# Two-layer convolution block: square roots and stores of the fractional planes before the end of the inverse transform, and output blocks at other steps

## The diff under test

Three things. The roots of the fractional planes are taken on ScalarE inside the inverse, behind plane 27, and the planes are stored in two halves, the fractional ones after the root and the Fourier ones after the last plane. The blocks of the last projection stand at other steps: three of them (0, 1, 2) in the mixes in place of two, one of these ahead of the wait for `gm`; seven in the inverse in place of eight, and most points one step later. The waits on the stores' semaphore count two stores per image.

```diff
--- before.py
+++ after.py
@@ -1088,10 +1088,9 @@
 
 
 
-        ON_MIXED = {0: 0, 2: 1}
-        ON_INVERSE = {1: 2, 5: 3, 9: 4, 13: 5, 17: 6, 21: 7, 25: 8, 29: 9}
-        ON_FORWARD = {3: 10, 8: 11, 13: 12, 18: 13, 23: 14, 28: 15}
-        ON_LAST = {n: k - 2 for n, k in ON_INVERSE.items()}
+        ON_INVERSE = {2: 3, 6: 4, 10: 5, 14: 6, 18: 7, 22: 8, 28: 9}
+        ON_FORWARD = {4: 10, 8: 11, 14: 12, 18: 13, 24: 14, 29: 15}
+        ON_LAST = {2: 0, 6: 1, 10: 2, 14: 3, 18: 4, 22: 5, 26: 6, 30: 7}
         LATER = 2
 
         def turns(forward, mixed, inverse, angles, eng):
@@ -1164,7 +1163,7 @@
 
                         sp.wait_ge(mix_mm, i * GROUPS + SEED)
                         sp.sem_inc(turn, 1)
-                        sp.wait_ge(cat_out, i * 16)
+                        sp.wait_ge(cat_out, i * 32 - 16)
                         sp.sem_inc(turn, 1)
                     for k in range(2):
                         sp.dma_start(gm[:, k, 0:FRAC], polar1[k].rearrange(by_block, k=8)).then_inc(gm_in, 16)
@@ -1174,9 +1173,13 @@
                     sp.dma_start(mp[0:P - 16, 17, 1:BOX + 1], rows[1:8, :, 0, BOX_AT:BOX_AT + BOX]).then_inc(gm_in, 16)
 
                 def store_cat(i):
+
                     sp.wait_ge(inv_a, i + (1 + SEED))
                     sp.sem_inc(turn, 1)
-                    sp.dma_start(cat[i].rearrange(by_row)[:, 16:48], po).then_inc(cat_out, 16)
+                    sp.dma_start(cat[i].rearrange(by_row)[:, 16:32], po[:, 0:16, :]).then_inc(cat_out, 16)
+                    sp.wait_ge(inv_v, i + (1 + SEED))
+                    sp.sem_inc(turn, 1)
+                    sp.dma_start(cat[i].rearrange(by_row)[:, 32:48], po[:, 16:32, :]).then_inc(cat_out, 16)
 
                 def regroup(i):
 
@@ -1217,7 +1220,7 @@
                 store_cat(nb - 2)
                 regroup(nb - 1)
                 store_cat(nb - 1)
-                sp.wait_ge(cat_out, nb * 16 + 16)
+                sp.wait_ge(cat_out, nb * 32 + 16)
 
             @block.gpsimd
             def _(pool):
@@ -1251,11 +1254,11 @@
                             pool.wait_ge(o_stored[(k + 3) % 4], m * (12 * BLOCKS) + 48 * ((k + 3) // 4))
                             pool.sem_inc(o_turn, 1)
                         if k + 3 == BLOCKS:
-                            pool.wait_ge(cat_out, m * 16 + 48)
+                            pool.wait_ge(cat_out, m * 32 + 80)
                             pool.sem_inc(o_turn, 1)
                         load_block(m + (k + 3) // BLOCKS, (k + 3) % BLOCKS, (k + 3) % 4)
 
-                pool.wait_ge(cat_out, 32)
+                pool.wait_ge(cat_out, 48)
                 pool.sem_inc(o_turn, 1)
                 for k in range(3):
                     load_block(0, k, k)
@@ -1361,6 +1364,8 @@
 
                 def mixed(i, early, m):
 
+                    if m is not None:
+                        block_first(m, 0)
                     pe.wait_ge(gm_in, i * 96 + (96 + 16))
                     q4 = FOUR // 4
 
@@ -1375,6 +1380,8 @@
 
                     for j in range(4):
                         group(j, [(11, gm[:, 1, j * 512:(j + 1) * 512])])
+                        if m is not None and j == 1:
+                            block_second(m, 0)
                     for j in range(4):
                         group(4 + j, [(12, gm[:, 1, FRAC + j * q4:FRAC + (j + 1) * q4])])
                     for j in range(4):
@@ -1382,13 +1389,16 @@
                     for j in range(4):
                         group(12 + j, [(9, gm[:, 0, j * 512:(j + 1) * 512])])
                     pe.wait_ge(mix_v, i * 5 + (1 + SEED))
+                    if m is not None:
+                        block_first(m, 1)
                     for j in range(4):
                         group(16 + j, [(tap, mp[:, 4 * j + tap // 3:4 * j + tap // 3 + 4, tap % 3:tap % 3 + BOX]) for tap in range(9)])
-                        if m is not None:
-                            if j in ON_MIXED:
-                                block_first(m, ON_MIXED[j])
-                            if j - 1 in ON_MIXED:
-                                block_second(m, ON_MIXED[j - 1])
+                        if m is not None and j == 0:
+                            block_second(m, 1)
+                        if m is not None and j == 1:
+                            block_first(m, 2)
+                        if m is not None and j == 2:
+                            block_second(m, 2)
                     for j in range(4):
                         pe.wait_ge(mix_v, i * 5 + (2 + j + SEED))
                         group(20 + j, [(10, gm[:, 0, j * 512:(j + 1) * 512])])
@@ -1478,11 +1488,11 @@
                                 square(early, (c - 19) // 2)
                             if c == 27:
                                 root(early)
+                        if c == 27:
+                            act.wait_ge(taken, base + (16 + SEED))
+                            nc.scalar.activation(po[:, 0:16, :], po[:, 0:16, :], ACT.Sqrt).then_inc(inv_a, 1)
 
                     copy_between(base, lambda n: P if n < 16 else HALFW, then)
-                    act.wait_ge(inv_v, i + (1 + SEED))
-                    nc.scalar.activation(po[:, 0:16, :], po[:, 0:16, :], ACT.Sqrt).then_inc(inv_a, 1)
-
                 def mixed(i, early, m):
 
                     act.wait_ge(ang_v, i * 2 + SEED)
@@ -1670,7 +1680,7 @@
                         close()
                         return
 
-                    dve.wait_ge(cat_out, i * 16 + 16)
+                    dve.wait_ge(cat_out, i * 32 + 16)
                     for c in range(32):
                         if c < 16:
                             dve.wait_ge(squared, i * 16 + (c + 1 + SEED))
@@ -1703,21 +1713,29 @@
                             for n in stages:
                                 polar(early, n)
 
+                    if m is not None:
+                        add_first(m, 0)
                     dve.wait_ge(gm_in, i * 96 + (96 + 16))
                     mark(v.tensor_tensor(mp[:, 1:17, 1:BOX + 1], gm[:, 0, 0:FRAC].rearrange("p (r w) -> p r w", w=SIDE)[:, :, BOX_AT:BOX_AT + BOX], msk[:, 1:17].unsqueeze(2).broadcast_to([P, 16, BOX]), ALU.mult))
                     linked()
                     v.tensor_tensor(mp[:, 0:18:17, 1:BOX + 1], mp[:, 0:18:17, 1:BOX + 1], msk[:, 0:18:17].unsqueeze(2).broadcast_to([P, 2, BOX]), ALU.mult).then_inc(mix_v, 1)
+                    if m is not None:
+                        add_second(m, 0)
                     form(0, 1, 2, 3, 4)
+                    if m is not None:
+                        add_first(m, 1)
                     select(0)
-                    between_steps(0, m, {0: ON_MIXED[0]})
+                    if m is not None:
+                        add_second(m, 1)
                     form(5, 6)
                     select(1)
-                    between_steps(LATER, m, {0: ON_MIXED[0]})
+                    if m is not None:
+                        add_first(m, 2)
                     form(7, 8)
                     select(2)
-                    between_steps(0, m, {0: ON_MIXED[2]})
+                    if m is not None:
+                        add_second(m, 2)
                     select(3)
-                    between_steps(LATER, m, {0: ON_MIXED[2]})
 
                 turns(forward, mixed, inverse, angles, dve)
 
```

## The program it belongs to

```python
def _gn(v, G=32): ...            # group norm over 32 groups, no scale

x = x + dffn(_gn(x), ...)        # layer 0: 1x1 conv, 2x2 FFT weights, 3x3 depthwise, gelu gate, 1x1 conv
v = _gn(x)                       # layer 1
x1 = _c1x1(v, conv1_w)           # 192 -> 48 channels
x_0, x_05, x_1 = (x1[:, :C0], x1[:, C0:C1 - C0], x1[:, C1 - C0:C1])   # 16 channels each
Fre = _frft2d(x_05.astype(C64), angle)
mag, pha = (jnp.abs(Fre), jnp.angle(Fre))
mag_out = _c1x1(_c3x3(mag * mask1, mag_s_w, mag_s_b) * mask1 + _c1x1(mag * mask2, mag_f_w, mag_f_b) * mask2, mag_w, mag_b)
pha_out = _c1x1(pha, pha_w, pha_b)
Fre_out = jax.lax.complex(mag_out * jnp.cos(pha_out), mag_out * jnp.sin(pha_out))
ifrft = jnp.abs(_frft2d(Fre_out, -angle))
fre = jnp.fft.rfft2(x_1)
fm, fp = (jnp.abs(fre), jnp.angle(fre))
mo = _c1x1(fm, conv_1_w, conv_1_b)
po = _c1x1(fp, conv_1_w, conv_1_b)
x_1o = jnp.fft.irfft2(jax.lax.complex(mo * jnp.cos(po), mo * jnp.sin(po)), s=(H, W))
x_0o = _c1x1(x_0, conv_0_w, conv_0_b)
x = x + _c1x1(jnp.concatenate([x_0o, ifrft, x_1o], axis=1), conv2_w)
```

## The kernel as it stood

| | |
|---|---|
| median of 3 runs | 8104.86 us (8103.6 to 8151.81) |
| profiled execution | 8112.85 us, span 8111.2 us |
| TensorE matmuls busy | 6556.8 us, 81% |
| VectorE busy | 2752.5 us, 34% |
| ScalarE busy | 2281.7 us, 28% |
| GpSimd busy | 1625.6 us, 20% |
| mean granted TensorE clock | 0.908 |

### One profiled run, no edit

One profiled execution on the slowest core, in us unless ns is written; L12 is line 12 of the kernel. 1 busy time (PEld: TensorE's weight loads), 2 busy tenths in 40 slices (PEclk: granted clock), 3 DMA queues, 4 the chain that ended last, 5 costly groups with the idle time before them and its releaser, 6 DMA issues. The chain is left out here.

```text
span 8111.2 us, 211248 instructions
## 1 busy us (share of the span) xinstructions
PE 6556.8 (81%) x86718; PEld 3421.9 (42%) x86718; DVE 2752.5 (34%) x4762; ACT 2281.7 (28%) x4814; POOL 1625.6 (20%) x2950
## 2 busy tenths in 40 slices
PE   0299899988989889998998898997664687888667
PEld 0144444444444444444444444444112454555333
DVE  7522222222222222222222222222003666676534
ACT  0133333332333233333333233332112333333210
POOL 0022212222222222222222222221000013333331
PEclk9999999999999999999999999998776899898778
DMA  8698989988889889898998889998994457777768
GB/s 345 215 223 217 223 197 224 219 201 217 220 207 225 215 203 220 217 225 195 219 222 202 217 212 211 230 228 200 247 247 111 90 140 219 212 221 216 208 198 267
DMA packets 1117502, 1728.22 MB, mean 213 GB/s; under 512 B 208893, under 2 KB 869166, under 8 KB 1090894
## 3 DMA queue, kind: packets, MB, share of 16 engines
q1 hardware_dynamic: 943502, 1210.91, 60.4%
q0 software_dynamic: 160320, 459.05, 20.5%
q10 hardware_dynamic: 12736, 44.06, 1.8%
HBM read 600.61 MB, written 293.86 MB: 110 GB/s over the span
## 5 line engine op out<-in xcount | busy, mean ns | idle before, releaser
L475 PE MATMUL ps_cv<-pa,mats 32*32 32x260 f32 x67584 | 1689.7, 400 | 443.1 <-issue 309.0
L407 POOL DMA_DIRECT2D gp<-gq x2112 | 1138.6, 558 | 4470.4 <-DVE gq L682 3843.9
L499 PE MATMUL ps_out<-gp,wout 128*128 128x256 f32 (+1 forms) x8448 | 1519.3, 385 | 59.6 <-issue 59.0
L682 DVE TENSOR_TENSOR gq<-ps_cv,gq 128x260 f32<-128x260 f32 (+1 forms) x2176 | 754.9, 410 | 2235.5 <-PE ps_cv L475 2228.1
L475 PEld LDWEIGHTS ps_cv<-pa,mats 32*32 32x32 f32 x67584 | 881.7, 105 | 1330.0 <-issue 1111.5
L499 PEld LDWEIGHTS ps_out<-gp,wout 128*128 128x128 f32 (+1 forms) x8448 | 1060.8, 163 | 509.4 <-issue 288.9
L450 PE MATMUL ps_in<-xs,wcur 128*128 128x512 f32 x2048 | 1134.3, 677 | 28.8 <-DVE bcur L724 24.5
L586 ACT ACTIVATE gq<-ps_cv 128x260 f32<-128x260 f32 (+1 forms) x2176 | 645.5, 384 | 1536.0 <-PE ps_cv L475 1532.2
L563 ACT ACTIVATE ha<-ps_in,bcur 128x512 f32<-128x512 f32 x1024 | 650.6, 688 | 1260.9 <-PE ps_in L453 1260.9
L696 DVE TENSOR_TENSOR xr<-ps_out,xr 128x512 f32<-128x512 f32 (+2 forms) x400 | 270.4, 676 | 1688.5 <-PE ps_out L499 1679.3
L450 PEld LDWEIGHTS ps_in<-xs,wcur 128*128 128x128 f32 x2048 | 371.8, 202 | 567.3 <-issue 479.3
(11 more groups left out here) (158 smaller groups left out, 4342.8 us busy)
## 6 DMA issues: line engine op xcount, KB each, us to landing
pa<-ha SPq DMA_DIRECT2D x2048, 130.0 KB
gp<-gq POOLq DMA_DIRECT2D x2048, 130.0 KB
pa<-ha SPq DMA_DIRECT2D x2048, 129.5 KB
st_x<-x SPq DMA_DIRECT2D x32, 3072.0 KB, 9.8
yin<-y_scratch SPq DMA_DIRECT2D x64, 1536.0 KB, 9.2
xs<-x SPq DMA_DIRECT2D x128, 512.0 KB
xr<-x SPq DMA_DIRECT2D x120, 512.0 KB
y_scratch<-xr SPq DMA_DIRECT2D x120, 512.0 KB, 5.5
```

What stands on the lines that cost most here:

```text
L407: pool.dma_start(gp[q][:, 2 * c + n, pos, 0:w], gq[pos:P:4, c, 4 * n:4 * n + 4, 0:w]).then_inc(g_in[c], 16)
L475: mm = nc.tensor.matmul(ps_cv[i][B * j:B * j + B, 0:w], mats[B * i:B * i + B, dr, 8 * k + u, :], pa[B * i:B * i + B, k, u, dr * W:dr * W + w],
L499: mm = nc.tensor.matmul(out[at, lo * n:(lo + 1) * n].rearrange("p (r qy w) -> p r qy w", qy=1 if tail else 2, w=PC), wout[:, a, P:P + Q] i ...
L682: ins = nc.vector.tensor_tensor(g, ps_cv[i][:, 0:w], g, ALU.mult)
```

## Measured

The kernel needs nearly the same time, 0.26% less.

The kernel after takes 8107.33 us (median of 20 runs, 8077.3 to 8132.78); over the same period the kernel before took 8127.54 us (median of 20, 8103.6 to 8153.77). The ratio is 0.9974 (95% interval 0.9962 to 0.9985): faster by about a quarter of a per cent, 20 us. The three runs of before that stand above the prediction happened to lie low for that kernel (median 8104.86). So the forecast of 8085 us can be held against the result in two ways: from its own base it is 20 us less, which is what was measured; from the median of 20 runs it is 42.5 us less, which is twice what was measured.

The account below looks back on a forecast made before the run. No single engine was taken as saturated; the limit moves between stretches, with VectorE pacing the mixes. Some 15 us over six block-carrying images plus perhaps 4 at the end made about 20 us (0.25%): 8085 us, between 8050 and 8120.

Parts of the forecast that it names:

- 2 to 3 us in each of six cycles: Stage of the fractional planes: net gain for each of the six images that carry blocks, some 15 us together.
- 4 us at the end: Behind the last inverse: last store halves, its root leaves the chain; perhaps 4 of 12.8 us before the next stage.
- That the store of the planes cannot start earlier, and so the mix loads start no sooner: SyncE's queue, steady loop: polar stores issue until 6981.7 us, long after the root's end at 6967.9, so no earlier loads.
- That VectorE limits the inverse and one block fewer gives about 2 us: Inverse, seven blocks not eight: where VectorE limits, a block's additions cost 1.28 and 0.69 us; about 2 us back per image.
- That block 0 goes into the 7.6 us hole of TensorE at nearly no cost, and the mixes give about 2 us: Mixes' start: block 0 fills TensorE's idle 7.6 us; its 2.58 us wait for VectorE goes, about 2 us per image.
- The rival that saw block 0's tile come late and forecast 8140 us: Mixes' start: tile not landed, VectorE holds the mask product; with the root's stall six images lose some 6 us each; chance unstated.
- That the root inside the inverse costs 1 to 2 us for each image: Inverse, step 27: the 1.91 us root moves where ScalarE already delays TensorE; 1 to 2 us lost per image.
- That the end gives perhaps 4 us: Behind the last inverse: half-size last store and no root in the chain save perhaps 4 of 12.8 us.

## Looking back

### Why the difference came out and the route to it was wrong

The main cause of the gain is this: two of the eight images' mixes waited long for the load of their planes, 26.35 and 37.14 us before, and the new steps of the output blocks let that load begin earlier. With those steps alone the kernel was at 0.9979 (0.9966 to 0.9993) of before, and with the root and the stores alone at 1.0000 (0.9988 to 1.0013); the full change was at 0.9974 (0.9962 to 0.9985). With the steps alone the two waits fell to 9.74 and 21.44 us, and the cycles that hold them (a cycle runs from one image's mixes to the next) to 200.0 and 201.9 us from 207.1 and 216.8, together 22.0 us; the three ordinary cycles gave 4.4 us together. The medians moved by 21.6 us.

Where the load's earlier start comes from can be read off in the same two cycles. In the first, the load began 7.2 us earlier in the cycle: 0.8 us because the polar stores ahead of it were issued earlier, and 6.4 us because it followed them by 42.4 us rather than 48.7. In the last it began 15.3 us earlier, 9.3 and 6.0 us. The first share is small in the first cycle because what the inverse saved (4.1 us up to the polar stores) the mixes ahead of it, with one block more, took back (3.3 us). The second share comes while the DMA engines are full: between the issue of the planes' store and the load their busy share was 1.15 and 1.04 in the two halves of 30 us. That it comes from fewer block transfers in the queues at the inverse's end is likely, but was only argued; no run moved the last blocks alone.

The forecast was 20 us less, 8085 us from a base of 8105. The difference of the medians came out at 20.2 us; the base was three low runs of a kernel whose median over 20 is 8127.54, and against that median 8085 us would be 42.5 us less. That the difference came out is luck: the forecast had 2 to 3 us in each of six cycles and 4 us at the end, and the profiled executions had 15.0 and 10.3 us in two cycles, -5.6, +1.4 and -2.0 us in three, and 2 us at the end. Its steps fared so:

- That the store of the planes cannot start earlier, and so the mix loads start no sooner: this is the step that failed, and it is where the gain came from. The loads began 28.4 us behind the polar store rather than 33.8 even in the cycle it was read from, and 37.3 rather than 48.7 where the mixes wait. The first fault is of choice: the step was read from a cycle in which the mixes do not wait for the load, and the two cycles that do, where its price stands, were not priced. The second is that the issue of the polar stores was taken as fixed at 19.5 us; it is a time spent in a shared queue, and it was 12.3 us after.
- That VectorE limits the inverse and one block fewer gives about 2 us: this step named the wrong engine. TensorE was busy for 68.45 of 70.9 us there. One block fewer, with the other new steps, took the inverse to 67.3 us, 3.6 less, of which 1.9 are TensorE's own work (66.55 busy) and the rest small waits for VectorE and ScalarE.
- That block 0 goes into the 7.6 us hole of TensorE at nearly no cost, and the mixes give about 2 us: half right. The hole went, and from the first matmul of the mixes to the inverse it was 52.3 instead of 57.3 us with the blocks' steps alone. But the first part of block 0 stands ahead of that matmul, behind a new wait of 3.14 us, since the addition of block 15 came to stand behind VectorE's last 3.37 us operation of the forward. With longer waits for block tiles (8.8 against 5.5 us) and for ScalarE (10.3 against 7.5 us), the stretch from the end of the inverse to the next mixes took 82.9 instead of 74.6 us, and the ordinary cycle gave 0.3 us where 2 to 3 were forecast. In the kernel after, the waits of TensorE for block tiles over the whole stage rose from 23.0 to 51.2 us. The rival that saw block 0's tile come late and forecast 8140 us named a wait that came once, 11.88 us at the last mixes, and there the load of the planes came another 8.32 us later, so it cost nothing.
- That the root inside the inverse costs 1 to 2 us for each image: this term was too small. In kernels without the statistics and layer 0, blocks at the old steps and two stores, the early root against the late one cost 17.4 us, with an inverse of 75.8 instead of 71.0 us. Of these 4.8 us, 1.8 are the longer wait of TensorE for ScalarE (2.78 against 0.98 us); the other 3.0 are TensorE's busy time for the same matmuls (71.55 against 68.56 us), with the clock granted at 0.51 for the steps behind that wait. The Trainium skill, "TensorE: Matmul & The Clock Gate", section "HAM oscillation — how this bites in real kernels", describes TensorE thrown back to the lower level by a wait and running cold behind it; the trace agrees, with 0.51 behind the wait and 1.00 at the same place without it. In the whole kernel the inverse of an ordinary cycle was 71.7 us with the full change against 67.3 with the blocks' steps alone.
- That the end gives perhaps 4 us: about 2 us were seen, 253.2 us from the inverse behind the last mixes to the first matmul of the last projection before and 251.2 after. With the blocks' steps alone, one store and the late root it was 251.4 us, so hardly any of the 2 us is due to the early root or the halved store. From the issue of the last store to the next stage it was 12.0 us for the half, against 10.8 us for the whole one.

What roots and stores bought, and paid: alone they took 10.1 and 8.4 us from the two waiting cycles, lengthened each of the five full inverses with blocks by 4.0 to 5.0 us and the three ordinary cycles by 9.5 us together; the medians show no gain, and one of up to 10 us is not excluded. Without the statistics and layer 0, two stores with the root left at the end took 2477.35 us (2475.17 to 2480.55) against 2485.18 (2482.09 to 2499.01) for the kernel before cut in the same way. This suggests that the split carries the gain of that part and the root's place takes it back; it rests on four and five runs. In the whole kernel that combination was not run. The full change has, besides, waits that neither part has alone: ahead of three inverses TensorE waited 6.89, 5.22 and 7.05 us for the load of `z`, where before had none of these, the blocks' steps alone one of 1.52 us, and the roots and stores alone none. What delays that load stays open.

### What to carry to other kernels

Where an average cycle is measured, look for the cycles that differ: price a step in the ones whose end waits for it, as two of them can hold most of the gain. Work on an engine that feeds TensorE is best put where TensorE pauses anyway; in the middle of a dense run the stall cost 1.8 us here and then 3.0 us more at the lower clock. The time that the polar stores took to issue, 12.3 us instead of 19.5, moved with work that is not theirs, so such a time is not to be carried over as fixed.

### What the runs showed of the hardware

- In the middle of an inverse, behind 2.78 us without a matmul, the granted clock was 0.51 and 0.50 for the next 9 us, and the four matmuls of a step's second part took 1.22 instead of 0.71 us. With a wait of 0.98 us at the same place it stayed at 1.00 to the inverse's end.
- Two stores of 1 MB in place of one of 2 MB let the load behind them start 38.0 instead of 48.8 us after the polar stores, in the kernels without the statistics and layer 0, with the root late and the blocks as before; at the last mixes it was 46.3 instead of 47.7 us. The Trainium skill, "DMA: Bandwidth & Descriptors", section "Issuing engines are not separate DMA queues", has transfers of different issuers use the same DMA engines; the trace of before agrees as far as it shows this: the issue of the polar stores took 10.0 and 10.5 us where no blocks run and 15.4 to 19.7 us where blocks are loaded and stored from another engine.
- A store of half the size behind the last plane did not let the next stage begin sooner behind it: 12.0 against 10.8 us from its issue to that stage's first load.
